# GpSimd's order around the last token rows of a routed expert layer: its constant fills and the last gate ratio

**Trace summary.** How to read it: one execution, slowest core, us unless ns; L and a number is a source line. 1 busy time by engine, 2 the same in 40 slices (tenths; PEclk the granted TensorE clock), 3 DMA queues, 4 the chain that set the end, 5 groups by cost and what they waited for, 6 DMA issues and landing times. The chain is left out here.

```text
span 881.7 us, 19709 instructions
## 1 busy us (share of the span) xinstructions
PE 708.1 (80%) x6550; PEld 550.0 (62%) x6550; DVE 710.4 (81%) x1855; ACT 566.2 (64%) x1172; POOL 585.0 (66%) x570
## 2 busy tenths in 40 slices
PE   6998999999998998699369978988984789476435
PEld 3776777777776776577247767877872567233134
DVE  4999988888888998489166757767876899889988
ACT  4666566767676664576046656666766787488756
POOL 4675588888887788677746544656555898188810
PEclk9999899999999999899769989999996999755759
DMA  8414532323232222757348778878775933000005
GB/s 241 137 38 141 109 129 66 134 68 131 96 104 80 91 97 103 256 169 227 115 144 266 225 205 252 253 249 256 232 235 174 353 98 108 15 1 0 1 24 169
DMA packets 95430, 127.69 MB, mean 145 GB/s; under 512 B 20529, under 2 KB 65153, under 8 KB 94305
## 3 DMA queue, kind: packets, MB, share of 16 engines
q1 hardware_dynamic: 85760, 108.00, 40.0%
q0 software_dynamic: 8672, 17.99, 5.9%
q10 hardware_dynamic: 896, 0.43, 0.2%
HBM read 82.76 MB, written 43.53 MB: 143 GB/s over the span
## 5 line engine op out<-in xcount | busy, mean ns | idle before, releaser
L590 POOL DMA_INDIRECT m_results<-a_probs,e_to x142 | 146.9, 1035 | 106.6 <-ACT a_probs L827 59.4
L614 POOL TENSOR_TENSOR a_probs<-a_probs,a_top 128x1024 f32<-128x1024 f32 x64 | 122.0, 1906 | 57.0 <-DVE a_top L1682 56.0
L805 ACT ACTIVATE room<-a_ps_s,e_bias 128x512 f32<-128x512 f32 (+1 forms) x160 | 102.0, 652 | 85.8 <-PE a_ps_s L1111 54.8
L571 POOL DMA_INDIRECT m_tokens_to<-r_rows,r_place x128 | 133.9, 1046 | 32.3 <-issue 32.1
L1702 DVE CAST e_hp<-room 128x512 fp32r<-128x512 f32 (+1 forms) x160 | 67.8, 424 | 78.7 <-remote 32.2
L722 ACT ACTIVATE a_probs_t<-a_ps_pt 128x512 f32<-128x512 f32 x128 | 69.8, 592 | 84.5 <-PE a_ps_pt L1011 84.1
L1704 DVE TENSOR_TENSOR e_hp<-room,e_hp 128x512 fp32r<-128x512 f32 (+1 forms) x160 | 102.8, 643 | 5.5
L1634 DVE TENSOR_TENSOR a_probs<-a_ps_s,a_mask 128x1024 f32<-128x1024 f32 x64 | 77.9, 1217 | 13.4 <-PE a_ps_s L892 7.5
L995 PEld LDWEIGHTS a_ps_o<-a_vals,a_probs_t 128*64 128x64 f32 x2048 | 69.3, 140 | 30.0 <-issue 29.0
L995 PE MATMUL a_ps_o<-a_vals,a_probs_t 128*64 128x18 f32 x2048 | 77.2, 214 | 8.2 <-issue 7.0
L1682 DVE TENSOR_REDUCE a_top<-a_probs 128x16 f32<-128x1024 f32 x64 | 77.2, 1206 | 0.1
(11 more groups left out here) (422 smaller groups left out, 1901.6 us busy)
## 6 DMA issues: line engine op xcount, KB each, us to landing
e_weights<-m_weights_to SPq DMA_DIRECT2D x80, 512.0 KB
m_weights_to<-r_parts SPq DMA_DIRECT2D x8, 1024.0 KB
room<-m_tokens_to SPq DMA_DIRECT2D x31, 264.0 KB
c_two<-m_results SPq DMA_DIRECT2D x3, 1536.0 KB, 10.8
a_ctx_in<-in_ctx_dram SPq DMA_DIRECT2D x17, 256.0 KB, 2.8
m_keys_t<-n_keys SPq DMA_DIRECT2D x16, 256.0 KB
m_values<-n_values SPq DMA_DIRECT2D x16, 256.0 KB
out_dram<-x_all SPq DMA_DIRECT2D x15, 256.0 KB, 2.4
```

The costliest lines, as they stand in the source:

```text
L571: pool.indirect_dma_start(tokens_to, bass.IndirectOffsetOnAxis(ap=place[:, k, q:q + 1], axis=0), rows[:, c % RING, q % CT, k, :], None).th ...
L590: pool.indirect_dma_start(results, bass.IndirectOffsetOnAxis(ap=to[:, v, r:r + 1], axis=0), y[:, v, r], None).then_inc(returned[v], 16)
L614: pool.tensor_tensor(probs[:, j], probs[:, j], top[:, j].unsqueeze(2).broadcast_to([P, HEADS, SEQ]), ALU.subtract).then_inc(shifted, 1)
L805: act.activation(h[:, c, at], ps_h[c][:, at], ACT.Gelu_apprx_tanh, bias=bias[:, n % ROWS, c:c + 1]).then_inc(h_sb, 1)
```

**Old kernel.**

| | before |
|---|---|
| time, median of 3 runs (lowest, highest) | 895.14 us (883.5, 896.34) |
| profiled execution, its own time | 883.5 us |
| its span in the profile | 881.7 us |
| granted TensorE clock, mean | 0.90 |
| busy: PE / DVE / POOL / ACT | 708.1 / 710.4 / 585.0 / 566.2 us |
| indirect DMAs of GpSimd: rows sent (L571), results returned (L590) | 128, 142 |

**Reference program.**

```python
x = x + tanh(g_xattn[0]) * attention_16_heads(layernorm(x), ctx)
# routed experts: 8 experts, the best 2 for each token
logits = xf @ router_w.T
probs = softmax(logits)
topk_probs, topk_idx = top_k(probs, 2)
topk_probs = topk_probs / sum(topk_probs)
h = gelu(einsum('nc,ech->neh', xf, w_fc) + b_fc)
out = einsum('neh,ehc->nec', h, w_proj) + b_proj
x = x + tanh(g_ffn[0]) * einsum('nec,ne->nc', out, combine)
x = x + tanh(g_xattn[1]) * masked_attention(layernorm(x), ctx)   # mask rows, 64 keys a sequence
x = x + tanh(g_ffn[1]) * quantised_ffn(layernorm(x))
```

**Patch.**

`last_ratio` moves ahead of `return_results(0)`. `return_results(1)` moves behind the sending of the last chunk's rows. The fills of `constants`, twelve small memsets and two waits for them, move from ahead of those sends to the place behind `return_results(13)` (`EARLY` is 13).

```diff
-        def constants():
-            pool.memset(magic[:, 0:1], MAGIC).then_inc(terms, 1)
...
-            pool.wait_ge(terms, 12)
-
@@
         powers(SUPERS - 1)
+        last_ratio()
         paced = 0
         return_results(0)
-        last_ratio()
-        return_results(1)
-        constants()
         for q in range(TILES - CT, TILES):
             send_rows(q)
-        for n in range(2, ETILES):
+        for n in range(1, ETILES):
             return_results(n)
+            if n == EARLY:
+                pool.memset(magic[:, 0:1], MAGIC).then_inc(terms, 1)
+                pool.memset(magic[:, 1:2], -MAGIC).then_inc(terms, 1)
+                pool.memset(eps[:], LN_EPS).then_inc(terms, 1)
+                pool.memset(term_k[:], 0.0).then_inc(terms, 1)
+                pool.memset(term_q[:], 0.0).then_inc(terms, 1)
+                pool.wait_ge(terms, 5)
+                for u in range(2):
+                    pool.memset(term_k[32:33, u, :, 1, :], -1e30).then_inc(terms, 1)
+                    pool.memset(term_k[64:65, u, :, 0, :], -1e30).then_inc(terms, 1)
+                pool.memset(term_q[0:1, :], 1.0).then_inc(terms, 1)
+                pool.memset(term_q[32:33, 0:SEQ], 1.0).then_inc(terms, 1)
+                pool.memset(term_q[64:65, SEQ:P], 1.0).then_inc(terms, 1)
+                pool.wait_ge(terms, 12)
```

**Effect.** Change in run time: +0.82%.

| | before | after |
|---|---|---|
| time, median of 20 runs (lowest, highest) | 884.93 us (880.79, 896.34) | 893.56 us (885.7, 903.15) |
| ratio to before, 95% interval | | 1.0082 [1.0052, 1.0111] |
| profiled execution, its own time | 883.5 us | 891.88 us |
| its span in the profile | 881.7 us | 890.2 us |
| granted TensorE clock, mean | 0.90 | 0.898 |

The change made the kernel slower, by 0.8%, with the same work on every engine. The 895.14 us shown of before was the median of three runs; over twenty it is 884.93 us. Ratios leave out runs more than 1.5% above the shortest of their kernel, and where one unusually short run leaves few by that (871.28 us, four of eleven of before in the first group of experiments; 876.07 us, five of twelve of the kernel with the fills alone moved), the medians of all runs are compared instead.

The account below looks back on a forecast made before the run. The prediction held that GpSimd's changed work hardly touches what sets the end: sends 1.5 us earlier, mostly off the path, in sum 0 to 1.5 us less. Likeliest was no change, 893.5 us, range 879 to 899.

Parts of the forecast that it names:

- the move of the second tile's four returns: Tile 1's returns, put behind the last sends: mostly off the path, with eight buffers before anyone needs theirs.
- the hole: From 420 to 450 us, TensorE busy 9.0 of 30 us while GpSimd issues indirect DMAs; cause not named.
- That GpSimd is off the path: GpSimd at 390 to 431 us: the change hardly touches what sets the end; only expert tile 13 needs the last rows.
- That the hole lasts as long as before: At 420 to 450 us: ends 1.5 us earlier if tied to GpSimd's burst; otherwise may shrink or grow much more.
- That the ratio first only moves what follows it: Ahead of the first returns: the ratio can't start before VectorE's choice at 398.48 us, so only those returns move.
- That the sends start 1.5 us earlier: Last chunk's sends: begin at about 409.1 instead of 410.57 us, once the gates are complete at 408.96 us.
- The strongest way to slower: At 420 to 450 us: the burst, unbroken and earlier, stretches the idle time some 18 us, to about 913 us.

Follow-up runs that it names:

- the first group of experiments: Four kernels, the changed kernel with one part undone or with rests added: medians 893.63, 891.08, 889.34 and 906.93 us, before 886.17 us.
- the kernel with rests: Changed kernel, with GpSimd waiting for landing after every fourth of the last chunk's sends and each returned tile up to the eighth: 906.93 us, before 886.17 us.

**Why the prediction missed.**

The forecast was no change or 1.5 us less. Measured was 0.8% more by the ratio, 893.56 us against 884.93 us. The predicted 893.5 us fits only because it was taken from a median of before, 895.14 us of three runs, that was itself about 10 us high. The direction was missed. The step that failed is the one that put the move of the second tile's four returns at nothing, as work off the path.

**The main cause.** The change is slower mainly because the second tile's four returns go behind the last chunk's sends: that move alone made the kernel 1.1% slower (1.0109, interval 1.0059 to 1.0158). The ratio ahead of the first returns adds about 0.4% by itself (1.0045, interval 1.0002 to 1.0088). Moving the fills costs nothing that can be seen (medians 891.36 us against 890.57 us). The three were measured on two chips and their sum, 1.5%, is somewhat more than the whole change cost, 0.8% where it was first measured and 1.4% beside the moves of the ratio and of the fills, so the shares are rough.

**Where the 8.6 us are lost** is not shown. From 410 to 465 us TensorE was busy 32.48 and 31.93 us in two traces of the kernel before, 28.07 and 27.73 us in two of the kernel after, which looks like lost work, but the matmuls are as many, 132 and 131 against 131 and 130; more of those before ran at the lower clock. From ScalarE's copy of the fifth expert tile's rows to GpSimd's last returning DMA it was 277.1 and 280.1 us before, 276.2 and 271.4 us after. Four single traces don't hold the difference that the medians of twenty runs show. The kernels with the second tile's returns late and only one or none of the other two moves point toward the hole: from that copy to the 45th of GpSimd's returning DMAs they took 104.3 to 105.6 us, against 97.5 to 102.2 us in the five traces with those returns ahead of the sends. But the two traces of the whole change, 102.2 and 100.5 us, are among the latter.

**That GpSimd is off the path.** The prediction held that nothing moved mattered, since only tile 13 needs the last rows and the second tile's results have eight buffers. Both are true of the data, and both miss how GpSimd acts here. Some 10 us into a row of indirect DMAs the other engines start 2 to 13 us behind the end of the instruction that they waited for, where otherwise it is about 0.1 us. With waits for landing put between every four of these DMAs TensorE was busy 39.5 of 40 us in the stretch where it had been idle, and the hole came back 100 us later in a run of 24; in all the kernel took 906.93 us, as its returns fell behind. So GpSimd's DMAs act on the other engines through the hole, not through their data. This is shown. That the 1.1% of the four returns come about through the hole is the likeliest way, and not shown.

**That the hole lasts as long as before.** The prediction saw the hole, saw GpSimd's DMAs beside it, said that it might end with them, and then gave it the same length. It changed: from TensorE's first gap over 3 us to its going on for good it was 31.5 and 33.5 us before, with two short stretches of work inside, and 26.9 and 25.9 us after, with none, so that the gaps in sum grew from 22.4 and 20.7 us to 26.9 and 25.9 us. In every trace GpSimd's run ended at one of its stops at every fifth DMA, counted from the first return. With the second tile's returns ahead of the sends the stops that count lie 22, 27 or 32 DMAs behind the first send; with them behind, 26 or 31. The runs in the traces were 27, 27, 22, 32 and 27 long with the returns ahead, and 26, 26, 31, 26 and 31 with them behind: ten of ten on a stop. So the move shifts the stops by four DMAs, 4 x 1.26 = 5 us, against the sends. That this shift is how the four returns cost their 1.1% is argued from these traces, not shown: the run alone doesn't give TensorE's loss (the one of 32 DMAs, with only the fills moved, left TensorE 157 matmuls from 410 to 465 us, more than any run of 26 or 27), and no kernel moved the stops alone.

**That the ratio first only moves what follows it.** It does, and more than was reckoned: in the trace of the kernel after GpSimd stood still 8.97 us for VectorE's choice, and the first returns, at 390.52 and 395.61 us in two traces before, came at 406.74 us, right in front of the sends instead of in a gap of their own.

**That the sends start 1.5 us earlier.** The gates did set the start, as said: the first send waited 2.24 us for them. Against the fifth expert tile it came 2 to 3 us earlier (14.0 us behind it, 16.0 and 17.0 before). No trace shows a gain from it, and the prediction had counted on none.

**The strongest way to slower** was named: a run unbroken by the fills stretches the hole by 18 us. The hole is a likely place, and the fills were the wrong part. Moved alone they cost nothing, and the change was 9 us slower, not 18.

**The starting point.** Two traces differed by 8.5 us, but some 6 us of it arose over the first five expert tiles, where GpSimd's program is still the same; a second trace of the kernel before had 36.6 us there instead of 31.4. One pair of traces would have put the cause in the wrong place.

**What to carry to other kernels.**

An engine that is never waited for by its data can still be on the path: look at what the others do while it issues a long row of indirect DMAs, and measure the time from one engine's end to the next one's start there. Where such rows are paced by a counter, moving a few DMAs across the count moves the stops, so check where each stop falls. Before a stretch is blamed by comparing two traces, take a second trace of the kernel before, and count its matmuls beside their busy time: at a lower clock the same work shows as more.

**What the runs showed of the hardware.**

The late hand-offs were not expected. From about 9 to 14 us into a run of back-to-back indirect DMAs (one each 1.26 us) most hand-offs between TensorE, ScalarE and VectorE took 2 to 13 us instead of 0.1 (in the kernel after 5.1, 4.3, 7.1 and 10.0 us), with the DMA engines mostly idle (share 0.15 to 0.22) and the instructions themselves as long as ever (GELU 0.69 us); TensorE's clock fell to its lower level, 0.50, while it idled. In the kernel with rests ScalarE went on 0.7 us after GpSimd had gone over from DMAs to memsets, and TensorE 7.6 us after. What holds the engines up is open: no run took the descriptors, the completions or the row size apart. It isn't the fetching of instructions: the kernel after fetched none from 425 to 455 us, and its engines went on at 449 us.

A lock on memory ports would be one guess. The Trainium skill, "SBUF — State Buffer", section "Who interferes with whom", says that only the port pair shared by VectorE and GpSimd causes contention, and that "PE and ACT never wait on anyone". The traces agree as far as instruction lengths go, 0.69 us for ScalarE's GELU in the hole; its waits of 8.09 and 12.61 us lie between instructions and so are something else.

The Trainium skill, "Perfetto Trace Analysis", section "Summary: the profiler window per engine type", lists the wait in the queue and the travel of the semaphore update among what is hidden for VectorE and ScalarE. That would fit the 4.3 us between ScalarE's end at 436.46 us and VectorE's start at 440.75 us, in which no row shows anything at work.
